# Attention over 324 tokens in order: two pairs of heads per step, all halo queries in one step

## What was changed

The core takes 324 tokens in order: the segment before its own, its 256, and 4 after. An item is one pair of heads, as queries (264 columns) or keys (324), each one matmul and one turn; the keys' cosines and sines and the 16 learned keys are scaled by -1/8, so that the scores come out negated and scaled, VectorE takes the minimum, and ScalarE uses it as it is. A step takes two pairs of heads of one tile of own tokens, both parities, in both score banks; step 6 takes all halo queries of 16 heads at once, on padded queries. There are nine steps where there were twelve units. Values are projected in six parts, the output in one bank for all 264 tokens, two pairs at a time; the sum with the input is made from that bank at the end of this stage. Eighteen fill matmuls are added. The start works on three tiles of 108 tokens. The queries' and keys' weights come in two loads.

```diff
-SPAN = OWN + 2 * SEG
-SPAN_TILES = SPAN // P
+SPAN = SEG + OWN + HALO
+ST0 = 108
+SPAN_TILES = SPAN // ST0
+KSEGS = 1 + OWN // SEG
 MARGIN = SEG - HALO
...
+ATTN_FILL = (2, 2, 2, 2, 2, 2, 2, 2, 1, 3)
...
+    STEPS, QUARTER, HALO_STEP, RING = 9, 4, 6, 3
+    ITEMS = 4 * QUARTER
+    SPLITS = (0, 0, 0, 1, 2, 3, 4, 4, 0)
+    V_PARTS = [(v, c) for v in range(2) for c in range(3)]
+    V_AHEAD = 2
...
+            def project_qk(i):
+                is_query, pair = item(i)
+                if i >= 2:
+                    pe.wait_ge(s_rot, 2 * (i - 1))
+                at = span(is_query)
+                nc.tensor.matmul(qk_bank[:, i % 2, 0:at.stop - at.start], a.wqk[:, i, :], w.U[:, at], start=True, stop=True).then_inc(s_qk, 1)
...
+            def scores(s):
+                if s >= 1:
+                    pe.wait_ge(s_exp, s)
+                if s == HALO_STEP:
+                    pe.wait_ge(s_qp, 3)
+                    nc.tensor.matmul(s_bank[:, 0, 0:KEYS], a.identb[:, :], a.mask[:, 2 * KEYS:3 * KEYS],
                                      start=True, stop=False, skip_group_check=True)
...
+                    for j in range(PAIRS):
+                        for side, keys in ((0, K[:, j, 0, :]), (1, Kn[:, j, :])):
+                            mm = nc.tensor.matmul(s_bank[SEG * side:SEG * (side + 1), 0, 0:keys.shape[-1]],
+                                                  QP[:, side, SEG * j:SEG * (j + 1)], keys,
+                                                  start=False, stop=(j == PAIRS - 1), skip_group_check=True)
+                    mm.then_inc(s_sc, 1)
+                    return
+                q, t = unit(s)
+                for odd in range(2):
+                    nc.tensor.matmul(s_bank[:, odd, 0:2 * KEYS], a.identb[:, :], a.mask[:, 0:2 * KEYS],
+                                     start=True, stop=False, skip_group_check=True)
+                for jj in range(2):
+                    for seg in range(2):
+                        for odd in range(2):
+                            at = HALO + P * t + SEG * seg
+                            mm = nc.tensor.matmul(s_bank[SEG * seg:SEG * (seg + 1), odd, jj * KEYS:(jj + 1) * KEYS],
+                                                  Q[DH * odd:DH * (odd + 1), 2 * q + jj, at:at + SEG],
+                                                  K[DH * odd:DH * (odd + 1), 2 * q + jj, 1 + 2 * t + seg, :],
+                                                  start=False, stop=True, skip_group_check=True)
                 mm.then_inc(s_sc, 1)
...
+            def values(s):
+                if s >= 1:
+                    pe.wait_ge(s_oev, s)
+                fill(nc, g, o_bank[:, :], ATTN_FILL[s])
+                pe.wait_ge(s_ptev, s + 1)
+                if s == HALO_STEP:
+                    pe.wait_ge(s_vev, 2 * len(V_PARTS))
+                    for head in range(HEADS):
+                        for side, rows, stationary in ((0, KEYS, V[:, 0, head * DH:(head + 1) * DH]),
+                                                       (1, HALO + PM, Vn[:, head * DH:(head + 1) * DH])):
+                            odd, at = head % 2, 2 * HALO * (head // 2) + HALO * side
+                            mm = nc.tensor.matmul(o_bank[DH * odd:DH * (odd + 1), at:at + HALO], stationary,
+                                                  PT[0:rows, s % RING, 0, SEG * side + HALO * head:SEG * side + HALO * (head + 1)],
+                                                  start=True, stop=True)
+                    mm.then_inc(s_av, 1)
+                    return
+                q, t = unit(s)
+                pe.wait_ge(s_vev, 2 * (3 * (q // 2) + t + 2))
+                for jj in range(2):
+                    for seg in range(2):
                         for odd in range(2):
+                            head = 2 * (2 * q + jj) + odd
+                            mm = nc.tensor.matmul(o_bank[DH * odd:DH * (odd + 1), P * jj + SEG * seg:P * jj + SEG * (seg + 1)],
+                                                  V[:, 1 + 2 * t + seg, head * DH:(head + 1) * DH],
+                                                  PT[:, s % RING, 2 * odd + jj, SEG * seg:SEG * (seg + 1)], start=True, stop=True)
                 mm.then_inc(s_av, 1)
 
...
+            def project_out(q, taken):
+                pe.wait_ge(s_vev, 2 * len(V_PARTS))
+                pe.wait_ge(s_oev, taken)
+                for pair in (2 * q, 2 * q + 1):
+                    mm = nc.tensor.matmul(v_bank[:, 0:WIN], a.wo[:, pair, :], OT[:, pair, :], start=(pair == 0), stop=(pair == PAIRS - 1))
+                return mm
...
             pe.wait_ge(a.s_early, 16 * a.early)
+            for i in range(4):
+                project_qk(i)
+                if i < V_AHEAD:
+                    project_v(i)
+            fill(nc, g, o_bank[:, :], ATTN_FILL[STEPS])
             pe.wait_ge(a.s_rest, 16 * a.rest)
+            pe.wait_ge(s_pm, 2)
+            for s in range(STEPS):
+                if s != HALO_STEP:
+                    pe.wait_ge(s_add, 4 * (unit(s)[0] + 1))
+                scores(s)
+                for i in range(4 + 2 * s, min(6 + 2 * s, ITEMS)):
+                    project_qk(i)
+                if s + V_AHEAD < len(V_PARTS):
+                    project_v(s + V_AHEAD)
+                if s == 6:
+                    modulation()
+                if s >= 1:
+                    transposes(s - 1)
+                if s >= 2:
+                    values(s - 2)
+            for q in range(2):
+                project_out(q, HALO_STEP + 1)
+            transposes(STEPS - 1)
+            values(STEPS - 2)
+            project_out(2, HALO_STEP + 1)
+            values(STEPS - 1)
+            project_out(3, STEPS).then_inc(s_y, 1)
...
+            def rope(i):
+                is_query, pair = item(i)
+                at = slice(0, n_q if is_query else n_k)
+                dve.wait_ge(s_qk, i + 1)
+                if i >= TURNS:
+                    dve.wait_ge(s_add, i - TURNS + 1)
+                nc.vector.stream_shuffle(S[:, i % TURNS, at], qk_bank[:, i % 2, at], NEIGHBOUR).then_inc(s_rot, 1)
+                if not is_query:
+                    dve.wait_ge(s_csk, 1)
+                nc.vector.tensor_tensor(T[:, i % TURNS, at], qk_bank[:, i % 2, at], turn(is_query, 0), ALU.mult).then_inc(s_rot, 1)
+                if i < 4:
+                    dve.wait_ge(s_rot, 2 * (i + 1))
+                    nc.vector.tensor_tensor(S[:, i % TURNS, at], S[:, i % TURNS, at], turn(is_query, 1), ALU.mult).then_inc(s_sin, 1)
+
+            for i in range(4):
+                rope(i)
+            for s in range(STEPS):
+                k = heads(s)
+                dve.wait_ge(s_sc, s + 1)
+                nc.vector.tensor_reduce(least(s), scored(s), AX.X, ALU.min).then_inc(s_mn, 1)
+                for i in range(4 + 2 * s, min(6 + 2 * s, ITEMS)):
+                    rope(i)
+                dve.wait_ge(s_exp, s + 1)
+                nc.vector.tensor_reduce(SM[:, s % 2, 0:k], PR[:, s % RING, 0:k, :], AX.X, ALU.add).then_inc(s_sum, 1)
+                dve.wait_ge(s_sum, s + 1)
+                nc.vector.reciprocal(RC[:, s % 2, 0:k], SM[:, s % 2, 0:k]).then_inc(s_rc, 1)
+                dve.wait_ge(s_rc, s + 1)
+                nc.vector.tensor_tensor(PR[:, s % RING, 0:k, :], PR[:, s % RING, 0:k, :],
+                                        RC[:, s % 2, 0:k].unsqueeze(2).broadcast_to([P, k, KEYS]), ALU.mult).then_inc(s_pr, 1)
...
+            nc.vector.tensor_tensor(gates, mag[:, :, :, :], sgn[:, :, :, :], ALU.mult).then_inc(s_gate, 1)
+            dve.wait_ge(s_gate, 7)
+            dve.wait_ge(s_y, 1)
+            nc.vector.scalar_tensor_tensor(out=w.X[:, :], in0=v_bank[:, 0:WIN], scalar=g.mod[:, 0, 2, 0:1], in1=w.X0[:, MARGIN:SPAN],
+                                           op0=ALU.mult, op1=ALU.add)
...
+            nc.gpsimd.memset(QP[:, :, :], 0.0).then_inc(s_qp, 1)
+            pool.wait_ge(a.s_rest, 16 * a.rest)
+            nc.gpsimd.tensor_scalar(K[:, :, :, SEG:KEYS], a.pmk[:, :, :].unsqueeze(2).broadcast_to([P, PAIRS, KSEGS, PM]),
+                                    -(DH ** -0.5), None, ALU.mult).then_inc(s_pm, 1)
+            nc.gpsimd.tensor_scalar(Kn[:, :, HALO:HALO + PM], a.pmk[:, :, :], -(DH ** -0.5), None, ALU.mult).then_inc(s_pm, 1)
+            for i in range(ITEMS):
+                is_query, pair = item(i)
+                at = slice(0, n_q if is_query else n_k)
+                if i >= 4:
+                    pool.wait_ge(s_rot, 2 * (i + 1))
+                    nc.gpsimd.tensor_tensor(S[:, i % TURNS, at], S[:, i % TURNS, at], turn(is_query, 1), ALU.mult).then_inc(s_sin, 1)
+                pool.wait_ge(s_sin, i + 1)
+                if is_query:
+                    nc.gpsimd.tensor_tensor(Q[:, pair, :], T[:, i % TURNS, at], S[:, i % TURNS, at], ALU.add).then_inc(s_add, 1)
...
+                    whole = slice(0, KSEGS * SEG)
```

(199 more changed lines are left out.)

156 lines of the change are left out of this document (37 added, 119 removed).

## The computation

```python
x = seq * rsqrt(mean(seq * seq) + eps) * g_norm        # seq: modulated layer norm of the input
q, k, v = split(x @ W_qkv, 3)                          # 16 heads of 64
q, k = q * cos + rotate_half(q) * sin, k * cos + rotate_half(k) * sin
# folded into segments of 64 tokens; 16 learned keys and values pm ahead of each segment's
k, v = concatenate((pmk, k)), concatenate((pmv, v))    # 80 keys per segment and head
scores = einsum('bhid,bhjd->bhij', q, k) * 64 ** -0.5
scores = where((j < 16) | (j - 16 <= i), scores, -1e30)
out = einsum('bhij,bhjd->bhid', softmax(scores), v) @ W_out
x = x + gate * out                                     # then layer norm, experts, layer 1
```

## Where the time went without the edit

| | before |
|---|---|
| median of 3 runs | 203.14 us (201.99 to 203.97) |
| the profiled execution | 201.32 us, span 199.2 us on core 4 (192.8 to 199.2 over the cores) |
| busy, of the span | PE 178.5 us (90%), DVE 105.3 (53%), ACT 93.8 (47%), POOL 82.2 (41%) |
| attention, scores to experts | 26 to 91 us: PE busy 59.50 us, granted clock 0.71 |
| experts | 91 to 155 us: PE busy 62.25 us, granted clock 1.00 |
| second layer | 155 to 199.2 us: PE busy 35.18 us, granted clock 0.80 |
| mean granted clock, by core | 0.825 to 0.889 |

### One profiled run, no edit

How to read it: one execution, slowest core, us unless ns; L and a number is a source line. 1 busy time by engine, 2 the same in 40 slices (tenths; PEclk the granted TensorE clock), 3 DMA queues, 4 the chain that set the end, 5 groups by cost and what they waited for, 6 DMA issues and landing times. The chain is left out here.

```text
span 199.2 us, 3721 instructions; the slowest of 8 cores (192.8 to 199.2 us)
## 1 busy us (share of the span) xinstructions
PE 178.5 (90%) x1287; PEld 140.8 (71%) x1291; DVE 105.3 (53%) x363; ACT 93.8 (47%) x240; POOL 82.2 (41%) x113
## 2 busy tenths in 40 slices
PE   7879899999959899877899999999999799999940
PEld 3443677678848698774797889999988568966430
DVE  0311599679961424502784457788786456233430
ACT  4333211476753334616787656566541259503400
POOL 0000548767999221110198569999930300000000
PEclk9975765599995555878999999999999999757886
DMA  5999998200000000005995000000000000000000
GB/s 95 259 305 229 432 282 250 73 3 2 5 0 3 0 0 0 5 0 205 401 299 204 2 0 3 2 0 0 3 0 3 2 0 2 3 0 0 0 26 10
DMA packets 6122, 15.48 MB, mean 78 GB/s; under 512 B 2643, under 2 KB 4051, under 8 KB 5587
## 3 DMA queue, kind: packets, MB, share of 16 engines
q1 hardware_dynamic: 5811, 15.13, 24.9%
q10 hardware_dynamic: 288, 0.07, 0.2%
HBM read 15.06 MB, written 0.13 MB: 76 GB/s over the span
## 5 line engine op out<-in xcount | busy, mean ns | idle before, releaser
L2390 POOL TENSOR_TENSOR own_eWL<-own_W_late,own_eWH 128x256 fp32r<-128x256 f32 x28 | 26.7, 962 | 4.8 <-ACT own_eWH L2365 3.8
L2371 ACT ACTIVATE own_SG<-own_g_ps 128x264 f32<-128x264 f32 x46 | 18.0, 392 | 16.6 <-PE own_g_ps L2291 16.1
L2480 DVE TENSOR_TENSOR own_TP<-own_SG,own_u_ps 128x264 f32<-128x264 f32 x36 | 15.3, 428 | 14.4 <-ACT own_SG L2371 12.3
L2486 DVE TENSOR_TENSOR own_TP<-own_TP,own_RB 128x264 f32<-128x264 f32 x44 | 21.9, 516 | 0.0
L2028 PEld LDWEIGHTS own_qk_bank<-own_wU,own_wqk 128*128 128x128 f32 x96 | 16.0, 248 | 6.3 <-issue 3.5
L2287 PE MATMUL own_g_ps<-own_Hh,own_eWH 128*128 128x264 f32 x46 | 19.8, 431 | 0.0
L2028 PE MATMUL own_qk_bank<-own_wU,own_wqk 128*128 128x128 f32 (+1 forms) x96 | 18.1, 337 | 1.0 <-DVE own_S L2103 0.5
L2221 ACT ACTIVATE own_PR<-own_s_bank,own_NM 128x80 f32<-128x80 f32 x48 | 11.7, 325 | 11.5 <-DVE own_NM L2118 11.5
L2175 POOL TENSOR_TENSOR own_eWL<-own_eW,own_eWH 128x256 fp32r<-128x256 f32 x14 | 9.8, 724 | 15.9 <-ACT own_eWH L2235 15.9
L2149 POOL TENSOR_TENSOR own_S<-own_S,own_cs 128x256 f32<-128x256 f32 x16 | 13.7, 854 | 4.8 <-DVE own_S L2103 4.8
L2519 PE MATMUL own_acc<-own_TP,own_W_late 128*128 128x264 f32 x56 | 15.3, 386 | 0.0
(11 more groups left out here) (284 smaller groups left out, 403.2 us busy)
## 6 DMA issues: line engine op xcount, KB each, us to landing
own_W_late<-in_wm SPq DMA_DIRECT2D x1, 3840.0 KB, 18.3
own_eW<-in_wm SPq DMA_DIRECT2D x2, 768.0 KB, 9.5
own_eW<-in_wm SPq DMA_DIRECT2D x1, 1536.0 KB, 15.4
own_W_late<-in_wm SPq DMA_DIRECT2D x1, 1536.0 KB, 6.1
own_wqk<-in_wqk SPq DMA_DIRECT2D x1, 1024.0 KB, 8.1
own_wc<-in_cws SPq DMA_DIRECT2D x1, 768.0 KB
own_wv<-in_wv SPq DMA_DIRECT2D x1, 512.0 KB, 10.2
own_wo<-in_wo SPq DMA_DIRECT2D x1, 512.0 KB, 10.4
```

The costliest lines, as they stand in the source:

```text
L2371: nc.scalar.activation(SG[:, c % 3, :], g_ps[:, c % 3, :], ACT.Silu).then_inc(s_silu, 1)
L2390: nc.gpsimd.tensor_tensor(e.WL[:, c % SPLIT_SLOTS, :, :], loaded(c, slice(0, 2)), e.WH[:, c % SPLIT_SLOTS, :, :], ALU.subtract).then_inc(e ...
L2480: nc.vector.tensor_tensor(TP[:, c % RING, :], SG[:, c % 3, :], u_ps[:, c % 3, :], ALU.mult).then_inc(s_t, 1)
L2486: nc.vector.tensor_tensor(TP[:, k % RING, :], TP[:, k % RING, :], RB[:, q, :], ALU.mult).then_inc(s_hh, 1)
```

## A guess before measuring

TensorE was taken to set the pace from first scores to experts: 34.3 us of work left, 48.6 busy us at mean clock 0.71, plus about 6 us idle, so 65 us become some 55; kernel 193 us, range 185 to 203.

## Timing with the edit

The edit cost 4.7% of the run time.

The changed kernel takes 211.64 us (median of 10 runs, 209.01 to 214.02) beside 202.04 us of the kernel before (10 runs, 199.42 to 203.97): 1.047 of the time before, 95% interval 1.039 to 1.055. It is slower by about 9.5 us, where I had forecast 193 us. Some executions are slowed by a lower granted clock and the ratio leaves them out; the profiled execution of the changed kernel (214.13 us) was such a one, so its parts are read as medians over the cores.

What follows compares the result with a forecast made beforehand.

Steps and rivals of the forecast that it cites:

- Fewer units, less work: First scores to experts: twelve units become eight and a halo step, leaving 34.3 us of TensorE work at full clock.
- The halo step: Added work in the attention stretch: one halo step, estimated at 3.0 us from the same full-clock prices.
- GpSimd costs nothing until the clock rises: Attention steps: GpSimd needs 3.8 us a step, 23 us for six, under TensorE's time at low clock.
- Idle time of about 6 us, into which the fills fit: First scores to experts: about 6 us of TensorE idle, which most of the 18 fill matmuls should fit into.
- The strongest way to be slower: Attention stretch: fills and serial chain keep TensorE's clock at half; stretch 68 us, kernel 206 us; chance of slower 0.11.
- the score banks: Attention steps: no longer double buffered over steps, which takes back a little in the last three steps.

## Review

### Why the prediction was wrong

The main cause of the slower time is the lead of the rotary turns, which the new order of heads took away. In the kernel before, what is projected and turned in one unit is used at the earliest three units later. In the changed one the keys of two pairs of heads are projected and turned in the step directly ahead of the one that needs them, so in steps 2, 4 and 6 TensorE stands (3.36, 2.32 and 3.95 us) until GpSimd ends the last sum (in the last case also its copies of the halo queries), and then GpSimd stands (3.01 us once) until TensorE has projected the next. With the same kernel projecting and turning one step earlier and nothing else changed, the time was 197.3 us beside 200.4 of the kernel before, ratio 0.983 where the change has 1.047. A second, smaller cause is the order of the halo step's small matmuls, which the second point tells.

Point by point:

- **Fewer units, less work.** I summed that twelve units become eight and that 34.3 us of work at full clock would be left of 42.0. This sum holds to within 2 us. Taken matmul by matmul, busy time times the clock granted meanwhile is 41.9 us before and 41.3 us in the kernel as changed (medians over the cores), of which 4.6 us are the fills, which I had left out of the sum. With the turns one step earlier and the halo values in a better order it is 37.3 us, so 32.7 without the fills (and without two projections of about 1 us, which there lie ahead of the first scores); that kernel took 190.1 us beside 200.4, and its stretch 51.6 us where I had forecast 55.
- **The halo step, mis-sized.** I took 3.0 us at full clock for the whole of it, from the prices of the old matmuls. Its 32 value matmuls alone took 8.21 us at a clock of 0.70; while the clock was full one started every 205 ns, which makes 6.6 us for all, where the old ones, 1.10 us for 16, would give 2.2. The old ones switched the output's half (64 of the 128 partitions) at every matmul and had 80 rows of weights each. The new ones alternate 80 and 20 rows, and the two of a head go to the same half. At the low clock the 32 take 9.78 us in that order, 5.03 us when the halves alternate (with 15 changes of height left instead of 31), 6.28 us when the heights are sorted and eight in a row go to one half, and 3.68 us with both: both conditions count, and they do not add up simply. With both set right and nothing else the stretch fell by 5.8 us, the kernel from 1.047 to 1.033 of the time before, with an interval of 1.002 to 1.064; on top of the earlier turns the same order brought 197.3 us to 190.1. The Trainium skill, in "TensorEngine Tiling (Array Packing)", section "Key Properties", says that changing the tiling mode drains TensorE and that different tiles can load and multiply in parallel. The runs agree with the second (3.68 against 6.28 us, where only the alternation of the halves differs), and with the first if weights of 80 and of 20 rows are different modes, which no run here shows (3.68 against 5.03 us, where only the number of changes differs). With 6.6 in place of 2.2 us the sum would have been 4.4 us of work longer, some 6 us at the old mean clock of 0.71, and the forecast an estimated 199 us: still faster.
- **GpSimd costs nothing until the clock rises: the step that failed.** I compared sums, 3.8 us of GpSimd per step against TensorE's longer step, and an item (one pair of heads, as queries or keys) indeed costs about the 1.9 us that I had said: product and sum took 1.5 to 1.8 us for queries and 1.9 to 2.2 us for keys. But a sum over a step says nothing on when the last result is asked for. In the first 10.77 us of the stretch GpSimd was busy for only 6.38, though TensorE waited 2.5 us for it there. The wait is one of order, and the diff shows it: the loop that turns items 4 + 2s and 5 + 2s stands in step s, and step 2 waits for eight sums, two of which are made from what step 1 projects. With each item one step earlier the idle time fell from 11.5 to 3.8 us and the stretch from 72.4 to 58.8.
- **Idle time of about 6 us, into which the fills fit.** It was 11.5 us, and the fills do not lie in it: the waits stand at the scores, the fills ahead of the values, where the trace has them right behind the transposes. Without the fills the kernel took 211.3 us beside 201.9, as slow as with them, though the 17 of them in this stretch (20 in all, not 18 as I wrote) keep TensorE busy for 7.2 us: not the cause of the loss, and no visible help. Without them the mean granted clock of the stretch was 0.70 instead of 0.73, and the halo values ran at the low clock on all eight cores instead of two.
- **The strongest way to be slower.** I named fills and the serial chain of scores, minimum and exponential, which would keep the clock at half, with 206 us. The outcome was slower still and had another cause; the clock was no worse than before (0.73 in the stretch, 0.71 before). I had also written that the score banks, both used in each step, would take back a little; that does not show: none of TensorE's waits in the changed kernel is for an exponential.
- **The start.** The first scores came 2.0 us later (28.4 against 26.4 us), which I had left out: by the medians over the cores the last load ended 1.2 us later, after it GpSimd scaled the learned keys in 2.3 us, where four copies took 1.0, and from there to the first scores it was 3.5 us, before 3.8. No run isolates it.

### What to carry to other kernels

When the order of a software pipeline is changed, write down for each producer in which step its result is made and in which it is first used, before comparing sums of busy time: here one step more of lead, at no extra work, was worth 13 us of 211. Two engines that are both half idle and wait for each other in turn are the sign of it. And price small matmuls by their neighbours, not by their columns: alternate the output halves, and sort by the number of rows.

### What the runs showed of the hardware

I had not expected the spread in 32 matmuls of 4 columns, which differ in nothing but their order. At the granted clock of 0.50 they took 9.78 us as the change has them, 6.28 with the heights sorted, 5.03 with the halves alternating and 3.68 with both; on cores with a higher clock the last three took 3.68 us at 0.95, 3.76 at 0.87 and 2.13 at 1.00. At the low clock that is 306 ns for a matmul in the worst order and 115 in the best, with 64 output rows each time.

The clock also followed the waits. Ahead of the halo step TensorE waited 3.93 to 3.95 us on all eight cores of the changed kernel, and the halo step's scores behind that wait ran at a granted clock of 0.50 on all eight, in 2.55 us. With the turns one step earlier the wait was 1.2 us, and on six of the eight cores the same scores ran at 1.00, in 1.45 us. The first 10.8 us of the scores do not show such a gain: their clock was 0.77 in the changed kernel and 0.74 with the earlier turns (medians over the cores). How much of the 13 us is the clock's and how much the waits' own stays open beyond the 7.7 us of idle time that the profiles show.
